# Attention and mixture-of-experts layer on eight cores: residual and chunk buffers moved, two residual tiles loaded during attention, casts paused for small loads, bf16 rows stored through ScalarE's queue

## What was changed

It moves buffers: `ACC` tiles 0 and 1 to places that are free in attention, the `gu` ring onto `ACC` tiles 0 and 2 to 7, and the `swd` quarters. SyncE loads `ACC` 0 and 1 within attention. GpSimd issues two casts, waits for the norm weights, issues eight more, waits for the first four heads' small rows ahead of the output weights, and leaves the last two casts until after the first `gu` loads. ScalarE's queue stores `ybf`. VectorE computes the first two shared products within `route`. The `hTs` load waits for chunk 8 of the last expert rather than the last one.

```diff
-NPRE0, NPRE = 12, 4 * NE
+NPRE0, NPRE1, NPRE = 10, 30, 4 * NE
+ACC_AT = (124928, 133120, 43008, 51200, 59392, 100352, 108544, 116736)
+GU_TILE = (0, 2, 3, 4, 5, 6, 7)
+SWD_AT = (4, 8, 8, 9)
...
-    swd = [sb(f"swd{i}", 100352 + 11264 * i if i < 3 else RD,
+    swd = [sb(f"swd{i}", (RD, 133120, 100352, 111616)[i],
...
-            e.wait_ge(s_y1f[k], 16)
+            e.wait_ge(s_y1f[GU_TILE[k]], 16)
...
-        pool_casts(e, 0, NPRE0)
+        pool_casts(e, 0, 2)
+        e.wait_ge(s_qwl, 16)
+        pool_casts(e, 2, NPRE0)
         e.wait_ge(s_qsc, 4 * NT)
+        for i in range(4):
+            e.wait_ge(s_qxl[i], 32)
         for i in range(WO_EARLY):
...
-                       NPRE0 + (5 * n + 6) // 2 if n < 7 else NPRE)
+                       NPRE0 + (5 * n + 6) // 2 if n < 7 else NPRE1)
...
         for k in range(RGU):
             load_gu(e, k)
+        pool_casts(e, NPRE1, NPRE)
...
+            if s in (8, 9):
+                t = s - 8
+                e.dma_start(ACC[t][:], XO[128 * t:128 * (t + 1), :]
+                            ).then_inc(s_xl[0], 16)
...
-        for t in range(NT):
-            if t == 3:
+        for t in range(2, NT):
+            if t == 5:
                 e.wait_ge(s_ao, ND)
...
-            if t < NT:
-                e.wait_ge(s_ybf, t + 1)
-                e.dma_start(Y1D[128 * t:128 * (t + 1), :], ybf[:]
-                            ).then_inc(s_y1d, 16)
...
-        e.wait_ge(s_eu, last)
+        e.wait_ge(s_eu, v_done(NP - 1, 8))
         e.wait_ge(s_hst[0], 16 * 6)
         e.wait_ge(s_hst[1], 16 * 5)
         e.dma_start(hTs[:].rearrange("p (f c) -> p f c", c=TC),
                     HTD.rearrange("f p c -> p f c")).then_inc(s_hl, 16)
+        e.wait_ge(s_eu, last)
...
+                e.wait_ge(s_ybf, t + 1)
+                e.dma_start(Y1D[128 * t:128 * (t + 1), :], ybf[:]
+                            ).then_inc(s_y1d, 16)
...
+        e.wait_ge(s_y1d, 16 * NT)
+        shared_hidden(0)
         e.wait_ge(s_rp, 1)
...
                                     ALU.mult, ALU.add), R_PKI)
+        shared_hidden(1)
...
-        e.wait_ge(s_y1f[NT - 1], 16)
+        e.wait_ge(s_y1f[1], 16)
         done(e.memset(Ygt[3][:], 0.0))
...
+        def shared_hidden(v):
+            fc, th = v // 2, v % 2
+            e.wait_ge(s_eu, v + 1)
+            e.wait_ge(s_es, v + 1)
+            e.tensor_tensor(hst[fc % 2][:, 512 * th:512 * (th + 1)],
+                            gs[v % 2][:], pU[v % 2][:], ALU.mult
+                            ).then_inc(s_eh, 1)
```

More of the change, by code:

```diff
@@ L170, in build_nc @@
               [128, D], BF16) for i in range(ND)]
-    ACC = [sb(f"ACC{i}", 43008 + 8192 * i if i < 3 else
-              100352 + 8192 * (i - 3), [128, D], F32) for i in range(NT)]
+    ACC = [sb(f"ACC{i}", ACC_AT[i], [128, D], F32) for i in range(NT)]
     y1T = sb("y1T", RA, [128, ND * TC], BF16)
@@ L201, in build_nc @@
            for i in range(NF)]
-    gu = [sb(f"gu{i}", 43008 + 8192 * i if i < 3 else
-             100352 + 8192 * (i - 3), [128, 32 * 128], BF16)
+    gu = [sb(f"gu{i}", ACC_AT[GU_TILE[i]], [128, 32 * 128], BF16)
           for i in range(RGU)]
@@ L654, in pool_program @@
                     load_gu(e, chunk(main, c) + RGU)
[L655 to L660, removed]
+                for n in range(4):
+                    if i + 1 == len(GROUPS) and c == SWD_AT[n]:
+                        e.wait_ge(s_eu, v_done(main, c))
+                        r = 128 * (4 * NE + n)
+                        e.dma_start(swd[n][:], WDN[r:r + 128, :]
+                                    ).then_inc(s_swd[n], 16)
                 if spill:
@@ L1205, in act_program, with route @@
                          ).then_inc(s_fy, 1)
-    def route(e):
+    def route(e, shared_hidden):
         r = rt
@@ L1578, in dve_program @@
                                 ALU.mult).then_inc(gd.up(), 1)
-        route(e)
+        route(e, shared_hidden)
         def gathered_copied(pos, h):
@@ L1588, in gathered_copied @@
             ).then_inc(s_gev, 1)
-        e.wait_ge(s_y1d, 16 * NT)
         for fc in range(NF):
@@ L1594, in dve_program @@
             for th in range(2):
[L1595 to L1600, removed]
+                if fc >= 1:
+                    shared_hidden(v_of(0, fc) + th)
                 if 5 <= fc < 9:
```

## What the kernel has to compute

```python
x = layernorm(x + attn(x) @ wo.T)          # 8192 x 2048, 32 query heads, 8 kv heads, head 64
# attn: RMS norm on q and k, ALiBi slopes, window of 1024 keys, softmax
logits = x @ gate_w.T                      # 8 experts, top 2, gates renormalised
routed = sum_e gate_e * (silu(x @ wg[e]) * (x @ wu[e])) @ wd[e]      # d_ffn 1408
shared = (silu(x @ swg) * (x @ swu)) @ swd
x = layernorm(x + routed + shared)
```

## Baseline

| | |
|---|---|
| time, median of 3 runs (range) | 1845.18 us (1843.65 to 1847.18) |
| profiled execution, its time | 1859.72 us |
| its span on the slowest core (3); all cores | 1858.1 us; 1814.2 to 1858.1 us |
| TensorE busy | 1531.0 us, 82% |
| VectorE, ScalarE, GpSimd busy | 37%, 31%, 16% |
| norm weights `qwb` | issued at 150.6 us, landed 35.0 us later |
| first residual load `ACC` | from 603.4 us, 30.5 us |

### Profiler output for the unedited kernel

The page is one execution under the profiler, slowest core; times in us unless marked ns, Lnnn a source line. Parts: engine busy times, 40 slices in busy tenths (PEclk is TensorE's granted clock), DMA queues, the critical chain, the costliest instruction groups (busy, mean ns, idle before and its releaser), DMA issues.

```text
span 1858.1 us, 26868 instructions; the slowest of 8 cores (1814.2 to 1858.1 us)
## 1 busy us (share of the span) xinstructions
PE 1531.0 (82%) x11613; PEld 922.1 (50%) x11668; DVE 680.8 (37%) x946; ACT 575.1 (31%) x776; POOL 288.3 (16%) x382
## 2 busy tenths in 40 slices
PE   4996895999999599689998784786778776897595
PEld 1442442666665254334485553574465655666242
DVE  1551663687777355501120111221121111211088
ACT  1210334999999011100012121231212221122212
POOL 2020001000000000211021122331232223221000
PEclk9998997999999899789999996998999988898798
DMA  9989999999999856756499999859995899939956
GB/s 160 173 133 130 113 110 137 122 117 115 116 118 116 228 153 174 193 91 142 101 157 233 177 238 185 169 108 211 259 166 125 162 210 224 167 90 215 291 204 223
DMA packets 66533, 304.55 MB, mean 164 GB/s; under 512 B 26976, under 2 KB 27360, under 8 KB 40800
## 3 DMA queue, kind: packets, MB, share of 16 engines
q0 software_dynamic: 49584, 202.65, 70.2%
q1 hardware_dynamic: 16832, 100.19, 15.7%
HBM read 557.36 MB, written 93.45 MB: 350 GB/s over the span
## 4 chain that ended last, share of the span: by engine, by line
PE 55%; DMA 33%; DVE 6%; issue 3%; POOL 2%; ACT 1%; another core or an unknown queue 0%; SPq 0%; ACTq 0%; DVEq 0%; POOLq 0%
DMA go<-wgu,spidx 10%; PE pd L1043 7%; PE Sps L873 7%; PE AOps L902 7%; PE pc L912 5%; PE pQ L829 5%; PE pU L970 4%; DMA wd<-wdn_b,spidx 4%; PE pG L962 4%; DMA pk<-Dsb,idxall 4%; DMA gu<-wgu 3%; PE pG L1017 3%; DMA Ygt<-y1d,idxall 3%; PE pK L788 3%; PE pV L808 3%
## 5 line engine op out<-in xcount | busy, mean ns | idle before, releaser
L1149 ACT ACTIVATE F<-Sps 128x1024 bf16<-128x1024 f32 x288 | 280.2, 1024 | 26.0 <-PE Sps L880 26.0
L1171 ACT ACTIVATE gs<-pG 128x512 bf16<-128x512 f32 x143 | 85.1, 597 | 550.3 <-PE pG L1017 317.2
L1043 PE MATMUL pd<-wd,hT 128*128 128x0 bf16 x1408 | 212.7, 300 | 38.4 <-ACT Dsb L1183 19.3
L1017 PE MATMUL pG<-ygT,gu 128*128 128x0 bf16 x1408 | 190.7, 294 | 25.4 <-DMA gu<-wgu 15.7
L1608 DVE TENSOR_TENSOR hT<-gs,pU 128x512 bf16<-128x512 bf16 x88 | 60.5, 688 | 344.1 <-PE pU L1025 272.3
L873 PE MATMUL Sps<-QTA,KTA 70*128 70x512 bf16 (+3 forms) x768 | 174.5, 329 | 12.2 <-DMA QTA<-r_all 12.0
L1183 ACT ACTIVATE Dsb<-pd 128x512 bf16<-128x512 f32 x176 | 96.3, 598 | 260.4 <-PE pd L1043 218.7
L1025 PE MATMUL pU<-ygT,gu 128*128 128x0 bf16 x1408 | 175.3, 279 | 1.9 <-issue 1.9
L902 PE MATMUL AOps<-F,VA 128*128 128x512 bf16 (+3 forms) x768 | 172.4, 327 | 0.2 <-ACT F L1149 0.2
L1043 PEld LDWEIGHTS pd<-wd,hT 128*128 128x128 bf16 x1408 | 99.6, 100 | 136.8 <-issue 24.0
L1017 PEld LDWEIGHTS pG<-ygT,gu 128*128 128x128 bf16 x1408 | 142.9, 105 | 44.1 <-DMA gu<-wgu 17.1
(11 more groups left out here) (203 smaller groups left out, 1686.4 us busy)
## 6 DMA issues: line engine op xcount, KB each, us to landing
gu<-wgu POOLq DMA_DIRECT2D x99, 1024.0 KB
wdn_b<-wdn POOLq DMA_DIRECT2D x32, 1408.0 KB, 51.6
wd<-wdn_b SPq DMA_DIRECT2D x32, 1408.0 KB
wqT<-wqt POOLq DMA_DIRECT2D x8, 1024.0 KB, 17.8
woT<-wot POOLq DMA_DIRECT2D x16, 512.0 KB, 27.3
ACC<-xo SPq DMA_DIRECT2D x8, 1024.0 KB, 27.9
y1f<-ACC SPq DMA_DIRECT2D x8, 1024.0 KB, 5.0
fin<-y1f SPq DMA_DIRECT2D x8, 1024.0 KB
```

The lines of the kernel that those rows point to most:

```text
L1017: i = e.matmul(pG[v % 2][:].shape_from_register(shape), w[:, 128 * a:128 * (a + 1)], yT[:, CAP * a:CAP * (a + 1)].shape_from_register(shap ...
L1043: i = e.matmul(pd[m % 3][:].shape_from_register(shapes[1 + a]), h[fc][:, 128 * a:128 * (a + 1)], wd[d % RWD][:, 512 * fc:512 * (fc + 1)] . ...
L1149: e.activation(F[G % 4][:], Sps[G % 2][:], AF.Exp).then_inc(s_ae, 1)
```

## A guess before measuring

The prediction took TensorE to bound the kernel, standing still for a few named things while the software DMA queue is full of weight casts. 9.5 + 10 + 17 + 11 + 3 = 50.5 us, less 4, gives 47: 1798 us, range 1784 to 1815.

## On the chip

The edit saved 1.1% of the run time.

The changed kernel took 1825.4 to 1827.0 us; its time is 0.989 of the time before (95% interval 0.9866 to 0.9915), about 20 us less. The forecast was 47 us less. (Two of five executions, in which one die ran at a lower clock, are left out of these numbers.)

The account below looks back on a forecast made before the run.

Parts of the forecast that it names:

- Norm weights: Before attention: with two casts instead of four queued ahead, the query norm weights land near 176 us; 9.5 us saved.
- First query rows: At attention's start: eight other early casts end near 282 us, so TensorE's 12.0 us wait for small rows shrinks to about 2; 10 saved.
- Residual: After attention: tiles 0 and 1 are already there and tile 2 is needed 28 us later, so the 18.8 us wait goes; 17 counted.
- First shared products: In routing: VectorE forms two shared products between routing steps, so the `hst` wait goes, 11 us; late casts cost zero.
- Restarts at the lower clock: After TensorE's waits the first matmuls run at the lower clock; four fewer or shorter restarts save 3 us.
- Tail: At the end: the 11.9 us `hTs` wait stays, as SyncE issues that load only after the last down-weight load.
- Take-back in the DMA-bound expert stage: Expert stage: it starts earlier with the same prefetch but is DMA-bound and cores vary, so 4 us are taken back.
- The rival: Expert stage: postponed casts and gate/up loads leave it short of weights, swallowing 50 us and 7 more, 1852 us; slower 0.02.

## Review

### Why the prediction was right in its direction and wrong in its size

The forecast was 47 us less, the measured gain about 20 us. The main cause: the change removed waits worth about what was forecast, and made two new ones that the forecast priced at nothing. One comes from two 1 MB residual loads ahead of small per-head rows in SyncE's queue (TensorE waits 13.8 to 19.2 us in attention), the other from two late weight casts beside the store of the first hidden chunk (TensorE waits 5.1 to 21.1 us). With the residual on ScalarE's queue and the casts issued one at a time in the middle of the shared expert, and nothing else altered, both waits were gone and the ratio went from 0.989 to 0.9746, 47 us below the time before.

- **Norm weights, 9.5 us expected.** Right. They were forecast to land at 176 us and landed just before 175.2; the wait fell from 22.2 us to 11.6 (9.0 to 11.6 by core).
- **First query rows, 10 us expected.** Right. With the early casts landed (the last at 281.6 us) and the output weights held back, the rows landed in 3.1 us, and the wait of 10.5 to 12.1 us by core fell to 2.4 or less. With the term above, attention begins 20.0 us earlier (306.8 to 286.8, medians of the cores' first score matmul).
- **Residual, 17 us expected.** The wait went as forecast, from 18.8 us to 1.0, but the step that failed was to put the cost of the two early loads at nothing, because the tiles are there when attention ends. Two loads of 1 MB, issued at 338 and 347 us into the queue that carries every head's rows, held a 2 KB row for 45.0 us, when TensorE needed it after 27, and attention ended where it did before (597.8 and 597.6 us), although it began 20 us earlier. With the two loads on ScalarE's queue, with equal bytes, that wait is gone and attention ends 13.6 us earlier; with the loads put back after attention it ends 21.2 us earlier and gives 23.3 back in the output projection. The Trainium skill, page "DMA: Bandwidth & Descriptors", section "Queues, rings and completion order", says that each DMA engine takes turns between queue rows, packet by packet, and works through the descriptors of a row in ring order. By that rule a short load comes after all that stands ahead of it in its own row, but takes turns with the other rows; the two traces agree (45.0 us behind the residual, no wait beside it). The same page of the Trainium skill, section "Issuing engines are not separate DMA queues", says that starting DMAs from several engines saves only the sequencer's time; here it saved a wait of up to 19.2 us, and the measurement decides.
- **First shared products, 11 us expected.** The mechanism acted: VectorE formed them at 742.4 and 755.2 us, within the routing steps, and the wait behind routing went. The step that failed was to price the two late casts at zero because the DMA engines are little over half busy there on average. That share, 0.54, was read from 800 to 900 us; the casts fall earlier, beside the first `gu` (gate/up) loads and three down-weight loads, where the share was 1.02 (742 to 798 us). There the store of the first hidden chunk (256 KB) took 42.1 us, and TensorE waited 11.0 us on the same line as before, for another reason (5.1 to 21.1 us by core). With the casts back at the end of attention this wait is gone; with the residual on ScalarE's queue, spreading them starts the experts 17.0 us earlier (893.1 to 876.1).
- **Restarts at the lower clock, 3 us expected of four fewer or shorter ones.** Not seen as such, since the new wait in attention brought one of its own. From 330 to 430 us the granted clock was 1.00 (the upper of its two levels, 2.4 GHz, throughout) on all cores before, 0.88 to 0.91 in the changed kernel after TensorE had stood still, and 1.00 again with the two loads put back after attention. Attention took about 20 us longer than before and the wait 17.4 (median), which leaves 2 to 3 us for that restart, an estimate. No run measures the 3 us by themselves; from 120 to 900 us the clock rose from 0.94 or 0.95 to 0.95 or 0.96, and to 0.97 with both new waits gone.
- **Tail, nothing expected.** Right. The `hTs` load still goes out right after the last down-weight load, and its wait is 9.2 to 18.5 us, median 13.1, where it was 10.1 to 14.1, median 12.2.
- **Take-back in the DMA-bound expert stage, 4 us expected.** Not seen. With both new waits removed the gain at the experts' start, 45.5 us (921.6 to 876.1), is within 2 us the gain of the whole kernel, 47 us.
- **The rival** (the expert stage short of weights, 1852 us) did not come: TensorE's waits for `go` (gathered gate/up weights) are 71.1 us after and 77.3 before on the profiled cores.

The sum: 47 forecast, less 13.6 us of the row wait and 17.0 us of the casts, gives 16; measured were 20. The 4 us between are as much as the take-back that did not come. Such a close match is in part luck: the 13.6 leaves out what ScalarE's issue cost (TensorE waited 3.0 to 5.3 us for it), and the 17.0 was measured with the residual moved.

### What to carry to other kernels

Before a large load is moved early into a busy stage, list what else its queue carries there and how soon that is needed; here a small load had 27 us of room, and 2 MB ahead of it took more. A mean DMA share of a half says little about the moment at which a batch is issued: look at which short store or load is on the path in the next 40 us, and issue bulk transfers between them (here later and one at a time, which no run separates). When a wait has gone in the forecast, read after the change who is named on the same line: it can be as long as before and have another cause.

### What the runs showed that was not expected

- One DMA issue from ScalarE held the engine for 6.34 us, the next from the same line, 17 us later, for 0.34 us. On the eight cores the first took 4.2 to 6.4 us. Only the first delayed the exponentials, and TensorE with them, by 3.0 to 5.3 us. Why the first is slow was not tried.
- Late bulk work crowds whichever short store is next. With the same two casts at the end of attention, and attention ending early, the first bf16 row store took 36.5 us; with them issued behind the first `gu` loads the hidden-chunk store, some 150 us later, took 42.1; once they were spread, no store kept TensorE waiting longer than before the change.
- Two repairs, the residual on ScalarE's queue and the two casts back at the end of attention, helped at the experts' start by 14.0 and 11.0 us and gave together 11.7 us (907.1 to 895.4), since the first moves the moment at which the second one's casts are in flight.
